# A conditional linear layer with residual: the second bias gather, the bias table's load and one group of ScalarE copies change places

## What was changed

ScalarE asks for x's third group before the bias table instead of after it. ScalarE's copies for groups 6, 8 and 10 come behind the evacuations of pairs 3, 4 and 5 instead of ahead of them; from the turn after pair 5's evacuation on the order is as before. TensorE gathers the second band after the first four groups' biases instead of ahead of the second transposes; it waits there for the first band's split alone, and for the second's ahead of the biases of groups 4 to 7.

```diff
         def _(act):
-            for g in range(2):
+            for g in range(3):
                 load_x_head(act, g)
             act.dma_start(table[:, :], bias).then_inc(table_loaded, 16)
-            load_x_head(act, 2)
...
             for m in range(PAIRS - 1):
                 copy_transposes(m + 1)
-                until = 2 * m + (4 if m == 0 else 5)
+                until = 2 * m + (4 if 2 * m < LANDED else 5)
                 for g in range(placed, min(until, GROUPS)):
                     place_weights(act, copy, 0, g)
                 placed = until
...
             products(0, False)
-            gather_bias(1)
             transpose_pair(1)
             pe.wait_ge(own_rows_made, 1)
-            pe.wait_ge(bias_split, BANDS)
+            pe.wait_ge(bias_split, 1)
             own_bias(0, False).then_inc(multiplied, 1)
             for g in range(1, TILES):
                 own_bias(g)
+            gather_bias(1)
             products(1)
             for m in range(1, PAIRS):
                 products(2 * m)
                 if m + 1 < PAIRS:
                     transpose_pair(m + 1)
+                if m == 1:
+                    pe.wait_ge(bias_split, BANDS)
```

## The program it belongs to

```python
def reference(x, itok, W, b):            # x (64,64,256), itok (64,), W (64,256,256), b (64,256)
    out = jnp.einsum('bsd,bdh->bsh', x, W[itok]) + b[itok][:, None, :]
    return x + out
```

## Baseline

| what | before |
|---|---|
| time, median of 3 runs | 57.34 us (56.7 to 57.76) |
| the profiled execution's own time | 57.58 us |
| its span in the trace | 55.8 us |
| TensorE busy with matmuls | 44.6 us (80%) |
| VectorE busy | 30.1 us (54%) |
| ScalarE busy | 24.3 us (44%) |
| all DMA | 19.34 MB, mean 347 GB/s |
| share of the chain that ended last: TensorE, DMA, VectorE | 69%, 11%, 5% |

### One profiled run, no edit

The page is one execution under the profiler, slowest core; times in us unless marked ns, Lnnn a source line. Parts: engine busy times, 40 slices in busy tenths (PEclk is TensorE's granted clock), DMA queues, the critical chain, the costliest instruction groups (busy, mean ns, idle before and its releaser), DMA issues.

```text
span 55.8 us, 1798 instructions
## 1 busy us (share of the span) xinstructions
PE 44.6 (80%) x599; PEld 26.8 (48%) x599; DVE 30.1 (54%) x82; ACT 24.3 (44%) x37; POOL 2.1 (4%) x14
## 2 busy tenths in 40 slices
PE   0002992999859899989999999999999999999400
PEld 0001931542624566466664765665476657565000
DVE  1944947400866967095628906885864487046400
ACT  0090060000199105977680893089929914900000
POOL 5900000000000000000000000000000000000000
PEclk9999999999999999999999999999999999999999
DMA  0689999999999999999999999999999999999860
GB/s 0 187 267 206 323 316 345 401 402 402 386 389 386 388 383 398 369 379 391 385 400 372 386 385 388 391 377 383 386 386 392 405 408 394 404 407 354 308 225 10
DMA packets 10635, 19.34 MB, mean 347 GB/s; under 512 B 1090, under 2 KB 1410, under 8 KB 10626
## 3 DMA queue, kind: packets, MB, share of 16 engines
q1 hardware_dynamic: 10114, 18.37, 89.9%
q10 hardware_dynamic: 512, 0.85, 5.3%
HBM read 21.05 MB, written 4.19 MB: 453 GB/s over the span
## 4 chain that ended last, share of the span: by engine, by line
PE 69%; DMA 11%; DVE 5%; SPq 3%; issue 3%; DVEq 2%
PE out_ps L391 52%; PE xt_ps L359 12%; DMA w_sb<-in_L_cond_W 9%; SPq L182 2%; PE out_ps L370 2%; DMA ids_row<-in_itok_B 2%; PE out_ps L401 1%; DVEq L139 1%; SPq L139 1%; DVE w_sb L172 1%; DVE bias_parts L325 1%; DVE rest L320 1%; DVE head L317 1%; DVE x_sb L335 1%; DVE head L323 1%
## 5 line engine op out<-in xcount | busy, mean ns | idle before, releaser
L391 PE MATMUL out_ps<-w_sb,xt_sb 128*32 128x256 f32 x512 | 31.5, 397 | 1.5 <-DMA w_sb<-in_L_cond_W 1.1
L391 PEld LDWEIGHTS out_ps<-w_sb,xt_sb 128*32 128x32 f32 x512 | 16.6, 113 | 14.1 <-issue 4.9
L219 ACT ACTIVATE w_sb<-w_sb x28 | 15.7, 620 | 5.0 <-DMA w_sb<-in_L_cond_W 5.0
L331 DVE TENSOR_TENSOR x_sb<-out_ps,x_sb 128x512 f32<-128x512 f32 x15 | 10.4, 691 | 12.6 <-PE out_ps L391 12.0
L219 ACT ACTIVATE xt_sb<-xt_ps 128x1024 f32<-128x1024 f32 x8 | 8.2, 1020 | 16.7 <-PE xt_ps L359 16.7
L172 DVE COPY w_sb<-w_sb x28 | 10.8, 424 | 1.8 <-issue 1.5
L359 PE MATMUL xt_ps<-ident,x_sb 128*128 128x128 f32 x64 | 10.5, 312 | 0.0
L359 PEld LDWEIGHTS xt_ps<-ident,x_sb 128*128 128x128 f32 x64 | 8.8, 210 | 2.9 <-issue 2.8
L406 PE MATMUL out_ps<-same,counters 64*33 64x64 bf16 x1 | 0.2, 208 | 5.3 <-DVE same L285 5.3
L317 DVE CAST head<-out_ps 128x256 bf16<-128x256 f32 x2 | 0.8, 425 | 4.5 <-PE out_ps L401 4.5
L406 PEld LDWEIGHTS out_ps<-same,counters 64*33 64x33 bf16 x1 | 0.1, 102 | 5.2 <-issue 5.2
(11 more groups left out here) (40 smaller groups left out, 8.8 us busy)
## 6 DMA issues: line engine op xcount, KB each, us to landing
w_sb<-in_L_cond_W SPq DMA_DIRECT2D x64, 256.0 KB, 6.8
x_sb<-in_x SPq DMA_DIRECT2D x6, 512.0 KB, 8.3
out<-x_sb SPq DMA_DIRECT2D x6, 512.0 KB, 6.8
x_sb<-in_x ACTq DMA_DIRECT2D x3, 256.0 KB, 3.5
out<-x_sb SPq DMA_DIRECT2D x3, 256.0 KB, 3.7
x_sb<-in_x SPq DMA_DIRECT2D x1, 256.0 KB, 5.4
out<-x_sb SPq DMA_DIRECT2D x2, 128.0 KB, 2.5
table<-in_L_cond_b ACTq DMA_DIRECT2D x1, 64.0 KB, 3.2
```

Source lines behind the costliest of these rows:

```text
L219: return nc.scalar.activation(dst, src, ACT.Copy)
L331: nc.vector.tensor_tensor(x_sb[:, g], out_ps[g % OUT_BANKS][:], x_sb[:, g], ALU.add).then_inc(added, 1)
L391: made = nc.tensor.matmul(rows_ps(g, j)[b * M:(b + 1) * M], xt_sb[:, g // 2 % XT_RING, g % 2, j, e, b * M:(b + 1) * M], matrix(g * G + b)[ ...
```

## Measured

The edit cost 2.7% of the run time.

The changed kernel takes 59.14 us (median of 6 executions, 58.18 to 60.33) against 57.19 us before (6 executions, 56.7 to 58.82). The ratio is 1.0274, with a 95% interval of 1.0212 to 1.0335. Ratios here leave out executions more than 1.5% above the fastest of the same kernel, so that they can differ from the ratio of two medians. The profiled execution took 58.71 us, with a span of 56.9 us, 1.1 us above the span before.

The account below looks back on a forecast made before the run. TensorE was taken to bound the kernel from about 13 us on; 57.34 us plus 1.08 us for the second gather and 0.93 us for ScalarE's copies gave 59.35 us, predicted as 59.4 us, between 58.3 and 60.7 us.

Parts of the forecast that it names:

- the copies' price: ScalarE's moved copies make TensorE wait ahead of groups 6, 8 and 10: 0.42, 0.09 and 0.42 us, 0.93 us in all.
- handing over: Between the end of ScalarE's copies and TensorE's products that need them: 0.13 us, counted within the wait of 0.42 us.
- the late gather's price: At group 2, TensorE waits for VectorE's second split, first addition and copies, so its products start 1.08 us later.
- The sum: Pieces up to group 2's products, laid end to end, reach 19.56 us; in total 57.34 plus 1.08 plus 0.93 is 59.35 us.
- what delays it there reaches the end: TensorE, at least nine tenths busy in almost every slice from 16 us on: nothing later wins a delay back.
- the transfers' new order: ScalarE's reordered transfers of x's third group and the bias table: taken as nothing.

## Review

### Why the prediction held in sum, and which of its terms were off

**The main cause.** ScalarE's copies of matrices for groups 6, 8 and 10, moved behind the evacuations (its moves of the transposes from PSUM to SBUF), make the kernel slower: with only them moved it took 1.0412 times the time before (1.0313 to 1.051; its four executions were 1.5% to 4.4% above the median before, so the size is rough), and with only them put back in the changed kernel 1.0003 (0.9963 to 1.0042). After its transposes TensorE has the products of one group, 1.86 us, before it needs both copies. ScalarE needs 1.02 us for the evacuation and 1.14 us for two copies behind it, of which 0.09 us run side by side, and 0.24 us pass until TensorE goes on. So TensorE stands idle three times, for 0.48, 0.16 and 0.48 us; the middle one is short because bias products of 0.33 us come first. And the 64 products of two groups, 3.59 us in one piece, become two pieces of 1.86 and 1.93 us. The three kernels traced with this move take 35.49 to 35.50 us from group 2's products to the last addition; the one before and three others without it, in VectorE's old order, 33.75 to 33.85 us.

**The step that missed, the copies' price.** The prediction put the moved copies at 0.93 us of waits (0.42, 0.09 and 0.42 us); they cost 1.68 us (0.68, 0.37 and 0.63 us) in the trace with only them moved. The waits were nearly right in size (1.12 us in all in the changed kernel), with a handing over of 0.24 us where 0.13 us had been taken from a wait for VectorE. The term that was left out altogether is the broken overlap between groups, some 0.56 us. Both could be read from the kernel before, at group 4, whose copies already stood behind an evacuation: two pieces of 1.86 and 1.93 us, with 0.15 us of waiting between them.

**The step that missed the other way, the late gather's price.** For the second band's gather moved behind the first bias products, the prediction counted 1.08 us, by VectorE's chain of second split, first addition and copies for group 2. With the gather moved alone, the time from the first products' end to group 2's products grew by 0.43 us (5.20 to 5.63 us). The mechanism is as forecast: the wait ahead of the first bias products, 0.88 us, went, and that ahead of group 2 grew from 0.26 us to 1.7 us, where 2.06 us had been forecast. Two sizes were off. The sum laid VectorE's pieces end to end, 1.88 us of split and 2.11 us from the first addition to the products; together they took 3.51 us, 0.48 us less, in the changed kernel as with the gather moved alone. Of the 0.65 us that the sum had too much, the other 0.17 us are overlap of TensorE's short pieces: with the gather moved alone, 2.12 us passed from the products' end to the gather's end, against the 2.29 us summed.

**The sum.** Forecast for TensorE were 2.01 us; the two parts measured 0.43 plus 1.68, that is 2.11 us. The total fitted by luck: two errors of 0.65 and 0.75 us stood against each other. The changed kernel's own trace has 0.72 and 1.69 us for these parts, and its first products started 0.33 us earlier; 0.29 us of the 0.72 us is that its transposes behind the first products still ran slowly (1.45 us against 1.16 us).

**The step that missed at the end, "what delays it there reaches the end".** The time rose by 2.74% of 57.19 us, 1.57 us (1.21 to 1.92 us), less than TensorE's 2.11 us: it agrees with the copies' 1.68 us alone. The late gather's 0.43 us shows in no time: 1.0004 alone, and 1.0003 together with the reordered transfers. One reason why the kernel before isn't bound by TensorE alone is shown: with the late gather and VectorE's second split behind the copies for group 2, the wait ahead of group 2 vanished and the time stayed (0.9997, 0.9956 to 1.0038), since ScalarE's copies for groups 6, 8 and 10, ahead of the evacuations there, then waited 2.29, 2.23 and 2.25 us for weights, and the late evacuations kept TensorE waiting: 1.34 us more at these three places. The gain at the head was so taken back by the weights. Why a loss of 0.43 us at the head is not seen isn't settled; the start of the first products alone differed by 0.6 us among traces of these kernels (9.04 to 9.69 us, once 10.46 us), but the interval of the time with the gather moved alone leaves room for a loss of 0.26 us at most. That stores queued ahead of the last ones lengthen the end of the kernel before, and so hide part of the loss, was tried by leaving out six of them in both kernels. From the last addition to the end it then took 3.22 us without them in the kernel before, where about 2.5 us had been forecast, and 2.76 us in the changed kernel, where 2.3 to 2.6 us had been: one trace each, which speak against it and settle nothing.

**What held.** Direction, time (59.35 us forecast, 59.14 us measured) and range held, with a rise of 2.01 us forecast, against 1.95 us between the medians and 1.57 us by the ratio. That the transfers' new order is worth nothing held too: with the late gather the kernel took 1.0004 times the time before without it and 1.0003 times with it, the bias table came 4.8 us after it was asked for instead of 3.2 us, and the first gather started at 7.33 us, 7.37 us before.

### What to carry to other kernels

When work moves behind another piece on an in-order engine, add up what that engine must now finish between the release and the next need (here 1.02 + 1.14 + 0.24 us, less 0.09 us side by side), and hold it against what the waiting engine has left to do (1.86 us); do this at every place where the pattern recurs, and look for a place where the kernel already has it: its wait can be read there. A wait can also cost the overlap that it breaks, here 0.68 us for a wait of 0.48 us. Removing a visible wait pays only if the next limit has slack: read who would wait next, here ScalarE for weights.

### What the runs showed of the hardware

The first 32 products took 3.64 us and 32 alike later 1.93 us, 1.9 times as fast, with the granted clock at 1.00 in both stretches of the profile. Where the speed changed differed among traces: the first 32 products took 3.21 to 3.64 us, and in the changed kernel the transposes behind them still took 1.45 us against 1.16 us. In the changed kernel TensorE's longest idle time after the first products, 1.66 us, did not bring the slow rate back: the 32 products behind it took 1.93 us, at a granted clock of 1.00. The Trainium skill, TensorE: Matmul & The Clock Gate, Part 1, states that the array begins at 1.2 GHz and goes to 2.4 GHz later, and that the number of slow matmuls varies from run to run; the durations agree with two rates at about that distance, while the granted clock of the profile shows only the upper one.
